# Routing of the two expert layers: logit products turned round, eight row buffers, gate weights found by products of their own

**Trace summary.** The page is one execution under the profiler, slowest core; times in us unless marked ns, Lnnn a source line. Parts: engine busy times, 40 slices in busy tenths (PEclk is TensorE's granted clock), DMA queues, the critical chain, the costliest instruction groups (busy, mean ns, idle before and its releaser), DMA issues. The chain is left out here.

```text
span 1873.6 us, 37459 instructions
## 1 busy us (share of the span) xinstructions
PE 1600.2 (85%) x13680; PEld 1356.4 (72%) x13680; DVE 1243.3 (66%) x3307; ACT 929.0 (50%) x2239; POOL 607.1 (32%) x812
## 2 busy tenths in 40 slices
PE   4999759998669999947999999967888649999996
PEld 4777545664459999936777887755565549999996
DVE  3788656776368998955555555444666468888885
ACT  1222124555237777734555555542665326666663
POOL 1233222221112332214656566531211112434332
PEclk9888867999769999978999999985999759999998
DMA  4000045551347778740000000006553235766664
GB/s 140 1 1 0 1 104 123 120 118 36 107 145 230 205 210 239 218 145 1 2 1 2 1 2 1 1 14 150 131 135 69 83 120 169 214 184 206 199 188 106
DMA packets 123577, 193.06 MB, mean 103 GB/s; under 512 B 14616, under 2 KB 97240, under 8 KB 120280
## 3 DMA queue, kind: packets, MB, share of 16 engines
q1 hardware_dynamic: 108816, 170.89, 30.9%
q0 software_dynamic: 14592, 19.93, 6.1%
HBM read 154.94 MB, written 37.75 MB: 103 GB/s over the span
## 5 line engine op out<-in xcount | busy, mean ns | idle before, releaser
L947 PE MATMUL e_U<-e_XT_lo,e_WU_hi 128*128 128x256 f32 (+1 forms) x1032 | 298.8, 290 | 2.8 <-DVE e_XT_lo L1174 2.8
L948 PE MATMUL e_U<-e_XT_hi,e_WU_hi 128*128 128x256 f32 (+1 forms) x1032 | 292.9, 284 | 0.0
L949 PE MATMUL e_U<-e_XT_hi,e_WU_lo 128*128 128x256 f32 (+1 forms) x1032 | 292.5, 283 | 0.0
L846 POOL DMA_INDIRECT e_y<-e_YS,e_to_u x76 | 121.3, 1596 | 378.2 <-DVE e_YS L1184 185.3
L947 PEld LDWEIGHTS e_U<-e_XT_lo,e_WU_hi 128*128 128x128 f32 (+1 forms) x1032 | 193.0, 187 | 6.6 <-DVE e_XT_lo L1174 3.6
L949 PEld LDWEIGHTS e_U<-e_XT_hi,e_WU_lo 128*128 128x128 f32 (+1 forms) x1032 | 193.0, 187 | 0.0
L948 PEld LDWEIGHTS e_U<-e_XT_hi,e_WU_hi 128*128 128x128 f32 (+1 forms) x1032 | 192.9, 187 | 0.0
L1166 DVE TENSOR_TENSOR e_WU_lo<-e_WU,e_WU_hi 128x512 fp32r<-128x512 f32 (+1 forms) x258 | 172.3, 668 | 14.5
L2218 ACT ACTIVATE a_PR<-a_S,a_negmax 128x128 f32<-128x128 f32 (+1 forms) x256 | 105.8, 425 | 138.5 <-DVE a_negmax L2150 110.7
L1652 ACT ACTIVATE x_PT<-x_T 128x1024 f32<-128x1024 f32 x128 | 130.8, 1022 | 74.9 <-PE x_T L1781 50.1
L993 ACT ACTIVATE e_WU_hi<-e_WU 128x512 fp32r<-128x512 f32 (+1 forms) x258 | 155.5, 603 | 0.0
(11 more groups left out here) (361 smaller groups left out, 4529.2 us busy)
## 6 DMA issues: line engine op xcount, KB each, us to landing
e_WU<-in_L_ffn_w SPq DMA_DIRECT2D x30, 1024.0 KB, 8.5
e_WU<-in_L_ffn_up_proj SPq DMA_DIRECT2D x23, 704.0 KB, 4.4
e_WU<-in_L_ffn_gate_proj SPq DMA_DIRECT2D x23, 704.0 KB, 5.8
e_WD<-in_L_ffn_w SPq DMA_DIRECT2D x15, 1024.0 KB, 12.7
e_WD<-in_L_ffn_down_proj SPq DMA_DIRECT2D x23, 640.0 KB, 7.6
x_k_rows<-x_K SPq DMA_DIRECT2D x16, 512.0 KB, 2.9
x_Ks<-x_k_rows SPq DMA_DIRECT2D x32, 256.0 KB, 4.4
x_q_rows<-x_Q SPq DMA_DIRECT2D x16, 512.0 KB, 2.9
```

The lines of the kernel that those rows point to most:

```text
L846: pool.indirect_dma_start(out=y_rows, out_offset=where, in_=YS[n][:, t, :], in_offset=None, compute_op=ALU.add).then_inc(s_ys[n], 16)
L947: pe.matmul(o, hi, XT_lo[n][:, kk, :], start=(kk == 0), stop=False)
L948: pe.matmul(o, hi, XT_hi[n][:, kk, :], start=False, stop=False)
L949: last = pe.matmul(o, lo, XT_hi[n][:, kk, :], start=False, stop=(kk == DT - 1))
```

**Timings so far.**

- time, median of 3 runs: 1870.32 us (1867.06 to 1874.44)
- the profiled execution: 1875.67 us, span 1873.6 us
- busy share of TensorE (PE), weight loads (PEld): 85%, 72%
- busy share of VectorE (DVE), ScalarE (ACT), GpSimd (POOL): 66%, 50%, 32%
- mean granted TensorE clock: 0.907
- layer 0: first transpose, logits read: 499.10 us, 523.65 us
- layer 1: first transpose, logits read: 1486.56 us, 1507.35 us

**Task.**

```python
def _L0_ffn_ref(x, router_w, router_b, w1, b1, w2, b2):   # E = 8 experts, hidden 1024
    logits = jnp.einsum('bsd,de->bse', x, router_w) + router_b
    probs = jax.nn.softmax(logits, axis=-1)
    top1 = jnp.argmax(probs, axis=-1)
    out = jnp.zeros_like(x)
    for i in range(E):
        h = jnp.einsum('bsd,df->bsf', x, w1[i]) + b1[i]
        a, g = jnp.split(h, 2, axis=-1)
        y = jnp.einsum('bsh,hd->bsd', a * jax.nn.sigmoid(g), w2[i]) + b2[i]
        out = out + jnp.where((top1 == i)[..., None], y, 0.0)
    return out

def _L1_ffn_ref(x, router_w, gate_proj, up_proj, down_proj):   # 8 experts, top 2, hidden 704
    scores = jnp.einsum('btd,de->bte', x, router_w).astype(jnp.float32)
    probs = jax.nn.softmax(scores, axis=-1)
    routing_weights, routing_idx = jax.lax.top_k(probs, TOP_K)
    routing_weights = (routing_weights / jnp.sum(routing_weights, axis=-1, keepdims=True)).astype(x.dtype)
...
    acts = jax.nn.silu(gate) * up
    expert_out = jnp.einsum('btef,efd->bted', acts, down_proj)
    return jnp.einsum('bted,bte->btd', expert_out, expert_w)
```

**Change tried.** The router's eight columns become the stationary operand of the logit products, and the transposed rows (256 columns of a batch entry) the moving one. The result, 8 by 256, lies in bank `CN` or `XB`; ScalarE copies it to `LT`, and two TensorE transposes per batch entry turn it back to rows by experts in `LG`. The normalized rows get eight buffers: the four of before and four in `WU[1]`, the second buffer of expert weights, whose load now waits until all rows are stored and transposed. In layer 1 `row_hot` has 32 buffers instead of four; the first set of products with it takes two columns per group, position and tile, and a second set, in bank `CN`, takes the three parts of the gate weights. VectorE forms the right sides of that second set after the one-hot rows, and reads its result after the first three weight splits of group 0.

```diff
@@ -605,7 +605,7 @@
     MOST = ROWS // GR
     KT = top * TILES
     COLS = 2 if top == 1 else 5
-    OHR = 4
+    OHR = 4 if top == 1 else KT
     glu_bias = "b1" in w
     MT = [(m * P, min(P, hidden - m * P)) for m in range((hidden + P - 1) // P)]
     NM = len(MT)
@@ -634,7 +634,10 @@
         H = [HT[n][:, 1, :] for n in range(2)]
         H_hi, H_lo = ([sb(f"H_{part}{n}", [P, SEQ], F32R) for n in range(4)] for part in ("hi", "lo"))
         YS = [sb(f"YS{n}", [P, TT, DM]) for n in range(2)]
-        HR = [XR[0], XR[1], YS[0], YS[1]]
+        wide = WU[1][:, :, :].rearrange("p a b -> p (a b)")
+        HR = [t[:, :, :] for t in (XR[0], XR[1], YS[0], YS[1])]
+        HR += [wide[:, n * SEQ * DT:(n + 1) * SEQ * DT].rearrange("p (t n) -> p t n", t=TT) for n in range(4)]
+        LT = [sb(f"LT{n}", [E, SEQ]) for n in range(2)]
 
         router = sb("router", [P, DT, E])
         if "router_b" in w:
@@ -679,7 +682,7 @@
         in_group = sb("in_group", [P, KT, GROUPS], BF16)
         rhs = sb("rhs", [P, COLS, KT, GROUPS], BF16)
         row_hot = [sb(f"row_hot{n}", [P, SEQ], BF16) for n in range(OHR)]
-        found = sb("found", [P, TT, COLS, GROUPS])
+        found = sb("found", [P, TT, 2, GROUPS])
         empty = sb("empty", [P, TT, GROUPS])
         token = sb("token", [P, TT, GROUPS])
         target = sb("target", [P, TT, GROUPS])
@@ -691,11 +694,13 @@
             w_part = [sb(f"w_part{n}", [P, KT], BF16) for n in range(3)]
             w_left = [sb(f"w_left{n}", [P, KT]) for n in range(2)]
             w_slot = sb("w_slot", [P, TT, GROUPS])
+            w_found = sb("w_found", [P, TT, 3, GROUPS])
 
         U = [bank(f"U{n}") for n in range(4)]
         Y = [bank(f"Y{n}") for n in range(2)]
         XB = bank("XB")
         CN = bank("CN")
+        LB = [CN, XB]
         TB, LG, RK, IDX = U[0:2], U[2], U[3], Y[1]
 
         s_load = sem("load")
@@ -705,7 +710,10 @@
         s_veps = sem("vareps")
         s_rstd = sem("rstd")
         s_h = sem("h")
-        s_hs = [sem(f"h_stored{n}") for n in range(4)]
+        s_hs = sem("h_stored")
+        s_lt = sem("logits_T")
+        s_lc = sem("logits_T_copied")
+        s_wx = sem("slot_weights")
         s_tr = sem("transposed")
         s_tc = sem("hT")
         s_lg = sem("logits")
@@ -752,7 +760,8 @@
             loads += [(rbias[:, :], w["router_b"].unsqueeze(0).broadcast_to([P, E]))]
         LOADED = 16 * len(loads)
         W_DMAS = 3 + (1 if REST else 0)
-        CG = COLS * GROUPS
+        CG = 2 * GROUPS
+        WG = (COLS - 2) * GROUPS
 
         def weights_in(g):
             return 16 * W_DMAS * (g // 2 + 1)
@@ -800,8 +809,10 @@
             load(0)
             for u in range(BATCH):
                 sp.wait_ge(s_h, 2 * u + 2)
-                sp.dma_start(h_rows[u * SEQ:(u + 1) * SEQ, :].rearrange("(t p) n -> p t n", p=P), HR[u % 4][:, :, :])\
-                  .then_inc(s_hs[u % 4], 16)
+                sp.dma_start(h_rows[u * SEQ:(u + 1) * SEQ, :].rearrange("(t p) n -> p t n", p=P), HR[u])\
+                  .then_inc(s_hs, 16)
+            sp.wait_ge(s_tr, BATCH)
+            sp.wait_ge(s_hs, 16 * BATCH)
             load(1)
             sp.dma_start(y_rows[0:ROWS, :].rearrange("(t p) n -> p t n", p=P), x[:, :, :]).then_inc(s_acc, 16)
             for g in range(2, GROUPS):
@@ -856,8 +867,7 @@
             pool.tensor_tensor(rhs[:, 1, :, :], in_group[:, :, :],
                                tile_no[:, :, :].rearrange("p k t -> p (k t)").unsqueeze(2).broadcast_to([P, KT, GROUPS]),
                                ALU.mult).then_inc(s_c1, 1)
-            for n in range(4):
-                pool.wait_ge(s_hs[n], 32)
+            pool.wait_ge(s_hs, 16 * BATCH)
             pool.wait_ge(s_go, 1)
             gather(0)
             gather(1)
@@ -873,11 +883,16 @@
         def _(pe):
             def route_logits(u):
                 pe.wait_ge(s_tc, u + 1)
+                for kk in range(DT):
+                    last = pe.matmul(LB[u % 2][0:E, 0:SEQ], router[:, kk, :], HT[u % 2][:, kk, :], start=(kk == 0),
+                                     stop=(kk == DT - 1))
+                last.then_inc(s_lt, 1)
+
+            def logits_turn(u):
+                pe.wait_ge(s_lc, u + 1)
                 for t in range(TT):
                     T = 2 * u + t
-                    for kk in range(DT):
-                        last = pe.matmul(LG[:, T * E:(T + 1) * E], HT[u % 2][:, kk, t * P:(t + 1) * P], router[:, kk, :],
-                                         start=(kk == 0), stop=(kk == DT - 1))
+                    last = pe.transpose(LG[:, T * E:(T + 1) * E], LT[u % 2][:, t * P:(t + 1) * P], ident[0:E, 0:E])
                 return last
 
             for u in range(BATCH):
@@ -887,13 +902,17 @@
                 for d in range(DT):
                     for t in range(TT):
                         c = d * SEQ + t * P
-                        last = pe.transpose(TB[u % 2][:, c:c + P], HR[u % 4][:, t, d * P:(d + 1) * P], ident[:, :])
+                        last = pe.transpose(TB[u % 2][:, c:c + P], HR[u][:, t, d * P:(d + 1) * P], ident[:, :])
                 last.then_inc(s_tr, 1)
                 if u == 0:
                     pe.wait_ge(s_load, LOADED)
                 if u >= 1:
                     route_logits(u - 1)
-            route_logits(BATCH - 1).then_inc(s_lg, 1)
+                if u >= 2:
+                    logits_turn(u - 2)
+            route_logits(BATCH - 1)
+            logits_turn(BATCH - 2)
+            logits_turn(BATCH - 1).then_inc(s_lg, 1)
             pe.wait_ge(s_const, 2)
             pe.wait_ge(s_ch, 1)
             for T in range(TILES):
@@ -910,15 +929,19 @@
 
             pe.wait_ge(s_c0, 1)
             pe.wait_ge(s_c1, 1)
+            for i in range(KT):
+                pe.wait_ge(s_oh, i + 1)
+                for t in range(TT):
+                    last = pe.matmul(IDX[:, t * CG:(t + 1) * CG], row_hot[i % OHR][:, t * P:(t + 1) * P], rhs[:, 0:2, i, :],
+                                     start=(i == 0 and t == 0), stop=(i == KT - 1), skip_group_check=True)
+                last.then_inc(s_ohf, 1)
             if top == 2:
                 pe.wait_ge(s_cw, 3)
-            for i in range(KT):
-                pe.wait_ge(s_oh, i + 1)
-                for t in range(TT):
-                    last = pe.matmul(IDX[:, t * CG:(t + 1) * CG], row_hot[i % OHR][:, t * P:(t + 1) * P], rhs[:, :, i, :],
-                                     start=(i == 0 and t == 0), stop=(i == KT - 1), skip_group_check=True)
-                last.then_inc(s_ohf, 1)
-            last = None
+                for i in range(KT):
+                    for t in range(TT):
+                        last = pe.matmul(CN[:, t * WG:(t + 1) * WG], row_hot[i][:, t * P:(t + 1) * P], rhs[:, 2:COLS, i, :],
+                                         start=(i == 0 and t == 0), stop=(i == KT - 1), skip_group_check=True)
+                last.then_inc(s_wx, 1)
 
             def x_transposes(g):
                 n = g % 2
@@ -980,9 +1003,16 @@
 
         @block.scalar
         def _(act):
+            def logits_copy(u):
+                act.wait_ge(s_lt, u + 1)
+                act.activation(LT[u % 2][:, :], LB[u % 2][0:E, 0:SEQ], ACT.Copy).then_inc(s_lc, 1)
+
             for u in range(BATCH):
                 act.wait_ge(s_tr, u + 1)
                 act.activation(HT[u % 2][:, :, :].rearrange("p d s -> p (d s)"), TB[u % 2][:, :], ACT.Copy).then_inc(s_tc, 1)
+                if u >= 1:
+                    logits_copy(u - 1)
+            logits_copy(BATCH - 1)
 
             def split(f):
                 f, n, m = f
@@ -1036,12 +1066,9 @@
 
             def h_of(u):
                 dve.wait_ge(s_rstd, u + 1)
-                if u >= 4:
-                    dve.wait_ge(s_hs[u % 4], 16)
-                    dve.wait_ge(s_tr, u - 3)
                 for t in range(TT):
                     T = 2 * u + t
-                    dve.tensor_scalar(HR[u % 4][:, t, :], x[:, T, :], mv[:, T, 0:1], rstd[:, T:T + 1], ALU.subtract, ALU.mult)\
+                    dve.tensor_scalar(HR[u][:, t, :], x[:, T, :], mv[:, T, 0:1], rstd[:, T:T + 1], ALU.subtract, ALU.mult)\
                        .then_inc(s_h, 1)
 
             for u in range(BATCH):
@@ -1129,15 +1156,16 @@
                 step(dve.tensor_copy(w_part[1][:, :], w_left[0][:, :]))
                 step(dve.tensor_tensor(w_left[1][:, :], w_left[0][:, :], w_part[1][:, :], ALU.subtract))
                 step(dve.tensor_copy(w_part[2][:, :], w_left[1][:, :]))
-                dve.wait_ge(s_ing, 1)
-                for n in range(3):
-                    dve.tensor_tensor(rhs[:, 2 + n, :, :], in_group[:, :, :],
-                                      w_part[n][:, :].unsqueeze(2).broadcast_to([P, KT, GROUPS]), ALU.mult).then_inc(s_cw, 1)
             for i in range(KT):
                 if i >= OHR:
                     dve.wait_ge(s_ohf, i - OHR + 1)
```

(22 more changed lines are left out.)

**Estimate beforehand.** Sorting waits for the last logit, with TensorE full at half clock and a buffer wait in layer 0. Terms -8.3, -4.5, -0.5 and -2 total -15.3 us, giving 1855 us, range 1849 to 1872.

**Effect.** Change in run time: -0.71%.

The changed kernel took 1853.82 us (median of 8 runs, 1849.70 to 1864.88) against 1870.16 us; ratio 0.9929, 95% interval 0.9911 to 0.9948. In a second comparison it took 1858.45 us (median of 6) against 1868.89 us, ratio 0.9949 (0.9929 to 0.9969). It is faster by 0.5 to 0.7%, some 10 to 16 us.

A forecast was written before the change was run, and what follows sets the result against it.

The forecast's parts named there:

- main argument: Logit batches of both expert layers: 2.45 us grows to 3.0 at half clock, 1.5 at full; which clock holds decides.
- Layer 0: Its routing: clock at half to 506.3, then five batches of 1.5 us; logits near 515.3 instead of 523.65, -8.3 us.
- Layer 1: Its routing: same course as layer 0, from 1486.6; logits near 1502.8 instead of 1507.35, -4.5 us.
- The index lists: Ahead of the gather: splitting index products saves little, as VectorE still does three weight products before reading indices; -0.5 us.
- A warm start of layer 1's experts: Second index set, some 6 us, fills TensorE's idle time; group 0 skips part of 5 us at half clock, -2 us.
- The later second weight load: The second expert weight load, now later, lands long before its use; no term in the sum.
- The strongest way to the other side: Narrow stationary operand doesn't raise the clock: layer 0 gains nothing, layer 1 loses 4.2 us, time 1874 us.

**Why the prediction held, and which of its terms were too large.**

**Main cause.** The change takes 10 to 11 us out of the routing of the two expert layers. By difference some 6 us of it are TensorE's clock, 3.8 us are its pause at the four-buffer ring in layer 0, and 0.8 us lie behind layer 1's logits. Logit products that move 256 columns, with the eight router columns stationary, brought the clock from half (1.2 GHz) to full (2.4 GHz) 5.2 to 7.4 us after the first transposes; under the old ones, which move 8 columns, it stayed at half to the end of the stage. With the eight buffers alone TensorE was busy for 19 us on end and the granted clock stayed 0.50; layer 1's stage was 23.70 us, exactly as before. With the turned products alone the clock reached 1.00, and layer 1's stage took 20.87 us. With both kinds of product in one kernel it reached 1.00 as well. Which property of the turned products does it isn't shown: they move more columns, and weight loads fill less of the time with them (2.62 of 6 us in the changed kernel at half clock, 4.33 of 7 us with both kinds, 10.26 of 10.5 us with the old ones and eight buffers), and no run has one without the other. The Trainium skill, TensorE: Matmul & The Clock Gate, "What's actually happening", says that the throttled state is the default and activity releases it. The rise in the turned stages agrees; the 19 us at 0.50 show that the busy time of a profile by itself doesn't tell whether the clock will rise.

**The turned products aren't cheaper in themselves.** At half clock they cost 1.80 us and 0.22 us for the turn against 1.6 us for the old ones. At full clock it is 0.96 + 0.21 us against 0.88 us, as a kernel that ran both showed. They win because 1.76 us a batch at full clock compare with 2.45 us at half. The prediction's main argument was that the batch grows at half clock, to 3.0 us, and that what counts is which clock holds. It was right: the batch took 3.07 us at half, though two parts of it missed in opposite ways (turn 0.4 us forecast, 0.22 measured; transposes 0.89 us before, 1.05 now).

**Layer 0, forecast -8.3 us, measured -6.3 and -7.3 us.** Here both parts are needed. The eight buffers alone gave 3.8 us (TensorE's pause at the ring), the turned products alone 1.4 us, since the clock fell again behind the pause; together they give more than the sum of 5.2 us. The forecast had the clock at half until 7.2 us after the first transpose; it rose after 7.4 and 5.2 us. Mis-sized was the batch at full clock, put at 1.5 us and measured at 1.76 us: products 0.96 us, transposes 0.59 us, turn 0.21 us. Over five batches that is 1.3 us, and the last products, copy and turn took 1.9 us, not 1.5. VectorE, which brings the rows of a batch in 1.57 us, didn't bound the stage.

**Layer 1, forecast -4.5 us, measured -3.3 and -2.6 us.** The forecast used the same course and the same 1.5 us a batch, so it is too large for the same reason. The eight buffers have no part in it: alone they left this stage at 23.70 us.

**The index lists, forecast -0.5 us, measured -0.6 us.** With two columns per group in the first set of index products the lists come 0.6 us sooner. The reason given was right too: VectorE does its 2.59 us of weight products ahead of the lists as before. With the splitting of the index products alone the kernel's time was 0.9991 of before (0.9975 to 1.0007), not to be told from nothing.

**A warm start of layer 1's experts, forecast -2 us.** This step failed. The second set of index products, which finds the gate weights, was to take some 6 us, to reach to the gathered rows and to keep the clock up. It took 3.92 us, TensorE then stood for 2.67 us, and the first expert products ran at half clock in all three profiled executions that have the second set. From the first expert product to the clock's rise it was 3.5, 4.2 and 5.5 us with the second set, and 5.3, 4.7, 3.2 and 5.7 us in the four executions without it. Layer 1's expert stage took 332.10, 332.75 and 333.31 us with it, 332.25 to 333.43 us without: no gain that can be told from nothing.

**The later second weight load** was put at nothing. TensorE waited for no weights in the first 28 us of either layer's expert stage, so the rows agree.

**The total, forecast 1855 us, measured 1853.82 us, then 1858.45 us.** The closeness of the first number is luck: the sum's terms came to 15.3 us and the stages show 10.4 and 10.8 us; the rest of the first comparison's 16.3 us didn't come again in the second, which gave 10.4 us. The untouched part ahead of layer 0's experts alone took 488.2 to 496.2 us in seven profiled executions, with the same code. The strongest way to the other side, that narrow stationary operands don't raise the clock, did not come: products with 8 stationary and 256 moving columns raised it in each of the eight stages profiled with them.

**What to carry to other kernels.**

Where TensorE is busy throughout and the granted clock stays at half, look at how few columns its products move and how much of the time weight loads take. Turning a product so that the long side streams paid here though it is no cheaper at either clock, and it paid most together with buffers that removed the pause behind which the clock fell. Where untouched stages differ by more than the effect, read the effect from the starts of the touched stages and repeat the comparison.

**What the hardware showed that I had not expected.**

- A stream of f32 products with 128 stationary and 8 moving columns, mixed with transposes, kept TensorE at the half clock through 19 us in which the profile has it busy without a break.
- The moment at which the same stream brought the clock up differed widely: between 5.2 and 7.4 us after the first transpose in the four stages of two executions of the same kernel, and 16 us in layer 0 but 7.3 us in layer 1 in the kernel with old and turned products together.
- After a pause of 3.35 us the clock fell only some 1.5 us after TensorE had resumed (turned products with the ring of four, layer 0); a pause of 0.8 us in layer 1 left it up.
- The four f32 transposes of a batch cost more in front of a turned product than in front of an old one: 1.05 against 0.89 us from their start to the product's at half clock, 0.59 against 0.50 us at full. Why wasn't tried.
